# ScalarE takes the rescaling and the first jump of the third layer's weights, the page copies wait for the adapter rows, and four engines' start is put in a new order

## The chip, the cores and the metric

The kernel runs on one core of one Trainium2 chip. The metric is the device time of one execution in microseconds; of several runs the median is taken.

## What is computed

Four layers add to the residual x (8 sequences of 128 tokens, 512 features). The first two are a matrix product with bias plus a low-rank adapter chosen by an id for each sequence; the third has a weight matrix that is rounded to a code book given at run time; the fourth is attention with 32 query heads, 8 key heads and a paged cache.

```python
x = x + x @ W0.T + b0 + (x @ A0[ids0].T) @ B0[ids0].T
x = x + x @ W1.T + b1 + 2 * (x @ A1[ids1]) @ B1[ids1]
delta = lora_B @ lora_A * 0.5                      # third layer, W2 is 512 x 512
normalized = (W2 + delta) / exp(scale_log)         # a scale for each row and group of 128 columns
quantized = cb[searchsorted(thresholds, normalized)]
x = x + x @ ((quantized - normalized + normalized) * scale + delta).T
q, k, v = x @ Wq.T, x @ Wk.T, x @ Wv.T             # q and k: rms norm, rope
keys, values = pages of the cache by block_table (16 pages of 32), then k, v of x
x = x + softmax(q @ keys.T / sqrt(128), masked by cache_seqlens) @ values @ Wo.T
```

## The kernel before

Every large product is taken in three matmuls of fp32r parts: an operand is split into a high half, which ScalarE copies (`*_high`), and a low half, the rest, which VectorE or GpSimd subtracts (`*_low`). Each engine runs its own queue in an order written out by hand; semaphores join them.

**Layers 0 to 2.** x is held turned, 4 chunks of 128 features by 1024 tokens, in two halves of 512 tokens. `first_chunks(c)` and `chunk(g, o)` are the base products of half g (g = 0, 1 layer 0; 2, 3 layer 1; 4, 5 layer 2), output chunk o. `adapters(l)` turns the gathered adapter rows, `hidden(g)` and `adapter(g, o)` are the two low-rank products. Behind the last `adapter(g, o)` of a half ScalarE takes `rows_high(g, o)` and VectorE `rows_low(g, o)`. The adapter rows come by an indirect DMA of GpSimd (L355, L357), which needs the row numbers and stands behind `scales()` (L389) in GpSimd's queue.

**The third layer's weights** are made in four row blocks k beside that: TensorE makes delta (`lora_delta`), ScalarE halves it, GpSimd's `normalise(k)` adds it to the weights (L396), multiplies by the reciprocal scales (L398) and adds the identity to delta (L401). Its first call waits for `scales_known()` of VectorE (L1256). GpSimd's `thresholds(k)` makes four of seven indicators (L412), VectorE's `own_indicators(k)` the other three (L1344), and `sum_jumps` adds up all seven in a bank of PSUM (`code`): the first as a multiply-add (L1324), three more (L1329), three plain adds (L1334). `quantised(k)` (L1351), `scaled(k)` (L1358), then `weff(k)` on TensorE (L937) turns the block, and ScalarE and VectorE split it.

**Attention** runs over 64 units (8 key heads by 8 sequences), in a loop of periods j = 2 to 65 that holds pieces of units j - 2 to j + 3. What of units 0 to 2 comes ahead of the loop is interleaved by hand with `chunk(5, o)`, with `last_high`/`last_low` (layer 2's result) and with `turn_rows`/`rows_out` (it is turned back to rows). For a unit: `project_kv`, `project_q`, squares, norm and rope (`rope_k`, `rope_q`, `q_sum`), `turn_k`, `turn_q`, `score(u, h)` for 4 heads, `mask_max` (L1400), `softmax`, `turn_probs` (L1025), `attend`, `output`. `k_load(u)` (L56) and `v_load(u)` (L62) are DMAs in ScalarE's queue.

**SP's queue.** It issues the input loads, then copies the pages that the block table names, one DMA each (L51, `pages_of`), in order of sequence, 16 for each. Between them stand the head weights' load (L297), the stores of layer 2's split result (`x_store`, L244), the mask loads (`mask_load(u)`, L261, which waits for all masked scores of unit u - 2), the reloads of x (L255) and of weights (L267). From the stores on 12 pages are copied a period, up to period 5. `k_load(u)` waits for all 16 pages of sequence u.

Of the kernel before, what the change touches and what calls it, by code (L numbers as in the profile page):

```python
# [12 lines left out]
ACT = mybir.ActivationFunctionType  # L13
ALU = mybir.AluOpType
# [50 lines left out]
def program(nc, x_t, ids0, ids1, codebook, table, lens, w0_t, b0, a0, bm0, w1_t, b1, a1, bm1,  # L65
# [4 lines left out]
    with ExitStack() as ctx:  # L70
# [109 lines left out]
        def row_bank(b):  # L180
# [7 lines left out]
            delta_done normed pool_step over_done over_own rescaled coded weff_done weff_hi mask_done mask_step mask_sent  # L188
# [48 lines left out]
        def _(sp):  # L237
# [36 lines left out]
            for c in range(C):  # L274
                sp.dma_start(xs[:, c, 0:HALF], x_t[c * P:(c + 1) * P, 0:HALF]).then_inc(S[f"ld_x0{c}"], 16)
                if c == 1:
                    sp.dma_start(ids_i[:, 0, :], ids0.partition_broadcast(P)).then_inc(S["ld_ids"], 16)
                    sp.dma_start(ids_i[:, 1, :], ids1.partition_broadcast(P)).then_inc(S["ld_ids"], 16)
                if c == 3:
                    sp.dma_start(cb_raw[:, :], codebook.partition_broadcast(P)).then_inc(S["ld_cb"], 16)  # L280
# [11 lines left out]
            sp.wait_ge(S["ld_table"], 16)  # L292
            pages_of(0)
# [37 lines left out]
        def _(pool):  # L331
# [59 lines left out]
            def normalise(k):  # L391
                if k == 0:
                    pool.wait_ge(S["ld_w2"], 16)
                    pool.wait_ge(S["scale_known"], 1)
                pool.wait_ge(S["delta_done"], k + 1)
                link(pool.tensor_tensor(w2n[:, k, :], w2n[:, k, :], delta[:, k, :], ALU.add))  # L396
                per_group = rscale[:, k * GROUPS:(k + 1) * GROUPS].unsqueeze(2).broadcast_to([P, GROUPS, DM // GROUPS])
                pool.tensor_tensor(by_group(w2n[:, k, :]), by_group(w2n[:, k, :]), per_group, ALU.mult)\  # L398
                    .then_inc(S["rescaled"], 1)
# [88 lines left out]
            normalise(1)  # L488
            normalise(2)
            thresholds(1)  # L490
            thresholds(2)
            normalise(3)
            angles()
            thresholds(3)
# [9 lines left out]
            normal(0)  # L504
            v_low(0)
            k_low(0)
            q_sum(0)
            q_scales(0)
            v_low(1)
            normal(1)  # L510
            k_low(1)
            q_sum(1)
# [12 lines left out]
        def _(act):  # L525
# [12 lines left out]
            def adapter_a_high(layer):  # L538
                act.wait_ge(S["misc_done"], JOB[f"TA{layer}"] + 1)
                copy(ah[:, layer, :, :].rearrange("p c r -> p (c r)"), misc_bank).then_inc(S["ad_hi"], 1)  # L540

# [176 lines left out]
            x_high(0)  # L718
            w0_in_high(0)
            x_high(1)  # L720
            w0_in_high(1)
            x_high(2)
            x_high(3)
            delta_half(0)
            w0_in_high(2)
            x1_high(0)
            x1_high(1)
            delta_half(1)
            x1_high(2)
            w0_in_high(3)  # L730
# [955 lines left out]
```

## Time and profile before

| | us |
|---|---|
| median of 3 runs | 1200.44 (1198.55 to 1200.86) |
| the profiled execution | 1200.27 |
| its span | 1198.5 |
| TensorE busy | 1173.6 |
| VectorE busy | 976.6 |
| ScalarE busy | 829.0 |
| GpSimd busy | 562.5 |

The span is the profiled part of one execution, and 1.8 us of its time lie around it. Busy time is a sum over instructions. A timeline row gives the start, the time taken, engine, line, operation, output from inputs and count, and in brackets how long the engine sat idle ahead of it and what ended that. "SPq" and "ACTq" are an engine's DMA issues. A row with a count over 1 joins neighbours, from the start of the first to the end of the last. Matmuls are pipelined: one that takes 0.39 us follows the one ahead of it by 0.23.

### The profile page before, as it was taken

The page shows a single profiled execution, that of the slowest core. Times are in us where ns is not written, and L with a number is a line of the kernel's source. Part 1 is how long each engine was busy: PE and PEld are TensorE (multiplying, and loading weights), DVE is VectorE, ACT ScalarE, POOL GpSimd, SP SyncE. Part 2 cuts the span into 40 slices and gives each one's busy share as a digit, 9 for nine tenths or more (in the row PEclk, how much of TensorE's full clock was granted, in tenths as well). Part 3 has the DMA queues.
Part 4 walks back from the last instruction along what each step waited for, and adds up shares of the span by engine and source line. Part 5 has one row for each costly group of instructions (what it writes and reads, how often), then busy time and mean ns, then how long its engine had stood idle before and what let it go on. Part 6 is the DMA issues. An engine that isn't in the chain of part 4 may idle for free.

```text
span 1198.5 us, 22283 instructions
## 1 busy us (share of the span) xinstructions
PE 1173.6 (98%) x6848; PEld 1030.4 (86%) x6848; DVE 976.6 (81%) x2023; ACT 829.0 (69%) x2257; POOL 562.5 (47%) x658
## 2 busy tenths in 40 slices
PE   6999999999999999999999999999999999999997
PEld 4877888888888888888888888888888888888886
DVE  6795687788888888888888888888888888888886
ACT  4235876677777777777777777777777777777674
POOL 3996344444544444444444445444454444543330
PEclk8999999999999999999999999999999999999999
DMA  8868998533333433334332343323333233332410
GB/s 296 298 202 238 257 291 284 149 110 100 104 77 107 110 98 103 78 109 111 97 104 77 110 111 94 105 77 111 110 93 102 82 110 109 94 99 72 107 45 36
DMA packets 209544, 151.87 MB, mean 127 GB/s; under 512 B 139705, under 2 KB 178890, under 8 KB 207378
## 3 DMA queue, kind: packets, MB, share of 16 engines
q1 hardware_dynamic: 42514, 114.52, 28.9%
q10 hardware_dynamic: 166464, 34.61, 14.0%
q0 software_dynamic: 448, 1.32, 0.3%
q8 instruction: 56, 0.92, 0.3%
q14 instruction: 62, 0.51, 0.1%
HBM read 144.11 MB, written 39.86 MB: 153 GB/s over the span
## 4 chain that ended last, share of the span: by engine, by line
PE 86%; SPq 5%; DVE 2%; issue 2%; DMA 2%; ACT 1%; POOL 0%; ACTq 0%; DVEq 0%
PE pt L1025 11%; PE sc L859 6%; PE sc L860 6%; PE sc L861 6%; PE py L859 6%; PE py L861 6%; PE py L860 6%; PE pq L861 5%; PE pq L859 5%; PE pq L860 5%; PE po L859 5%; PE po L861 5%; PE po L860 5%; SPq L51 2%; PE pkv L861 2%; PE pkv L860 2%
## 5 line engine op out<-in xcount | busy, mean ns | idle before, releaser
L527 ACT ACTIVATE ph<-pt 128x512 fp32r<-128x512 f32 x320 | 190.1, 594 | 101.4 <-PE py L861 69.7
L1185 DVE TENSOR_TENSOR pl<-pt,ph 128x512 fp32r<-128x512 f32 x320 | 218.5, 684 | 45.7 <-ACT ph L527 45.5
L1475 DVE SCALAR_TENSOR_TENSOR acc<-po,inv_total,acc 128x512 f32<-128x512 f32 x253 | 189.5, 749 | 17.4 <-issue 16.8
L859 PE MATMUL sc<-kh,qh 128*128 128x320 f32 x512 | 163.8, 320 | 2.3 <-DVE mx L1400 1.8
L425 POOL TENSOR_SCALAR k_mean<-sums 128x1 f32<-128x1 f32 x64 | 12.2, 191 | 317.5 <-ACT squares L634 317.4
L860 PE MATMUL sc<-kl,qh 128*128 128x320 f32 x512 | 158.7, 310 | 0.0
L861 PE MATMUL sc<-kh,ql 128*128 128x320 f32 x512 | 158.2, 309 | 0.0
L1400 DVE CUSTOM_DVE_ANT_0 w_first<-sc,mask_u 128x640 f32<-128x640 f32 x128 | 104.6, 817 | 48.4 <-PE sc L861 47.5
L1400 DVE CUSTOM_DVE_ANT_0 probs<-sc,mask_u 128x640 f32<-128x640 f32 x128 | 104.6, 817 | 48.2 <-PE sc L861 47.3
L681 ACT ACTIVATE w_first<-w_first,shift,q_scale 128x640 f32<-128x640 f32 x128 | 118.2, 923 | 4.3
L681 ACT ACTIVATE probs<-probs,shift,q_scale 128x640 f32<-128x640 f32 x128 | 118.2, 923 | 4.2
L446 POOL TENSOR_TENSOR w_first<-w_first 128x512 f32<-128x512 f32 x64 | 83.4, 1303 | 80.3 <-DVE w_first L1416 80.2
L457 POOL TENSOR_TENSOR vl<-v_raw,vh 128x512 fp32r<-128x512 f32 x64 | 83.5, 1304 | 79.4 <-ACT vh L527 79.4
L859 PE MATMUL pq<-w_half,x_unit 128*128 128x512 f32 x256 | 111.1, 434 | 0.4 <-DVE ql L1185 0.4
L451 POOL TENSOR_TENSOR kl<-k_raw,kh 128x512 fp32r<-128x512 f32 x64 | 83.3, 1301 | 48.9 <-ACT kh L527 48.9
L859 PE MATMUL py<-ph,vh 128*128 128x512 f32 x256 | 106.1, 414 | 0.0
L859 PE MATMUL po<-w_half,oh 128*128 128x512 f32 x253 | 104.8, 414 | 0.7 <-DVE ol L1185 0.7
L859 PEld LDWEIGHTS sc<-kh,qh 128*128 128x128 f32 x512 | 96.6, 189 | 8.4 <-DVE mx L1400 2.6
L860 PEld LDWEIGHTS sc<-kl,qh 128*128 128x128 f32 x512 | 96.7, 189 | 5.3
L861 PE MATMUL pq<-w_half,x_unit 128*128 128x512 f32 x256 | 100.8, 394 | 0.0
L464 POOL TENSOR_TENSOR w_half<-w_raw_u,w_half 128x640 fp32r<-128x640 f32 x56 | 88.7, 1584 | 25.0 <-ACT w_half L527 25.0
L861 PE MATMUL py<-ph,vl 128*128 128x512 f32 x256 | 100.3, 392 | 0.0
(279 smaller groups left out, 3326.1 us busy)
## 6 DMA issues: line engine op xcount, KB each, us to landing
kv_batch<-in_pages SPq DMA_DIRECT2D x128, 256.0 KB, 4.0
x_unit<-x_parts SPq DMA_DIRECT2D x62, 512.0 KB, 4.4
w_raw_u<-in_w_units SPq DMA_DIRECT2D x56, 320.0 KB, 4.9
k_raw<-kv_batch ACTq DMA_DIRECT2D x64, 256.0 KB, 3.6
v_raw<-kv_batch ACTq DMA_DIRECT2D x64, 256.0 KB, 2.8
mask_u<-mask_rows SPq DMA_DIRECT2D x64, 256.0 KB, 3.3
x_parts<-parts SPq DMA_DIRECT2D x6, 512.0 KB, 5.6
w_first<-in_w_units SPq DMA_DIRECT2D x1, 2560.0 KB, 10.9
```

Source lines behind the costliest of these rows:

```text
L446: pool.tensor_tensor(qr[:, :, :], q1[:, :, :], q2[:, :, :], ALU.add).then_inc(S["q_roped"], 1)
L457: pool.tensor_tensor(vl[:, u % 2, :, :], v_raw[:, :, :], vh[:, u % 2, :, :], ALU.subtract)\
L464: pool.tensor_tensor(w[:, 1, w_cols(n)], w_raw_u[:, :], w[:, 0, w_cols(n)], ALU.subtract)\
L527: return act.activation(dst, src, ACT.Copy, **kw)
L681: act.activation(probs[p][:, h, :], probs[p][:, h, :], ACT.Exp, bias=shift[:, p, h:h + 1], scale=q_scale[:, p, h:h + 1], accum_out=total[: ...
L859: pe.matmul(bank, hi, mhi, start=first, stop=False)
L860: pe.matmul(bank, hi, mlo, start=False, stop=False)
L861: return pe.matmul(bank, lo, mhi, start=False, stop=last)
L1025: mm = pe.transpose(pt[:, k % 2, h * T:(h + 1) * T], probs[u % 2][:, h, n * P:(n + 1) * P], ident[:, :])
L1185: return dve.tensor_tensor(dst, src, hi, ALU.subtract)
L1400: dve.tensor_tensor_reduce(out=probs[p][:, h, :].rearrange("p (s k) -> p s k", s=2), in0=sc[:, :, 0:KH], in1=mask_u[:, p, :].rearrange("p ...
L1475: dve.scalar_tensor_tensor(out=acc[:, u % B, :], in0=out_bank(u, h)[:, :], scalar=inv_total[:, u % 2, h:h + 1], in1=acc[:, u % B, :], op0= ...
```

## The change

- **ScalarE** gets `rescaled(k)`, which multiplies a row block by its reciprocal scales in four pieces of 128 columns and gives the semaphore `rescaled`, and `first_jump(k)`, the first of the seven steps of a sum, as an activation with scale and bias.
- **GpSimd's** `normalise(k)` is left with the sum (new semaphore `summed`) and the identity, and waits for no scale; **VectorE's** `sum_jumps(k, 0, 4)` starts with its second step.
- **SP** issues the ids and the code book behind the four input chunks, and waits for layer 0's adapter rows (`ld_adapt0`) ahead of the first page copy.
- **TensorE's** `hidden(0)` gets a wait of its own for all four split input chunks (`x_lo`).
- The orders of ScalarE, VectorE, TensorE and GpSimd ahead of the loop are new. The loop itself is as it was.

```diff
-                if c == 1:
-                    sp.dma_start(ids_i[:, 0, :], ids0.partition_broadcast(P)).then_inc(S["ld_ids"], 16)
...
             sp.wait_ge(S["ld_table"], 16)
+            sp.wait_ge(S["ld_adapt0"], 32)
             pages_of(0)
...
             def normalise(k):
                 if k == 0:
                     pool.wait_ge(S["ld_w2"], 16)
-                    pool.wait_ge(S["scale_known"], 1)
                 pool.wait_ge(S["delta_done"], k + 1)
-                link(pool.tensor_tensor(w2n[:, k, :], w2n[:, k, :], delta[:, k, :], ALU.add))
-                per_group = rscale[:, k * GROUPS:(k + 1) * GROUPS].unsqueeze(2).broadcast_to([P, GROUPS, DM // GROUPS])
-                pool.tensor_tensor(by_group(w2n[:, k, :]), by_group(w2n[:, k, :]), per_group, ALU.mult)\
-                    .then_inc(S["rescaled"], 1)
+                pool.tensor_tensor(w2n[:, k, :], w2n[:, k, :], delta[:, k, :], ALU.add).then_inc(S["summed"], 1)
+                pool.wait_ge(S["summed"], k + 1)
...
+            def rescaled(k):
+                act.wait_ge(S["summed"], k + 1)
+                act.wait_ge(S["scale_known"], 1)
+                for g in range(GROUPS):
+                    cols = w2n[:, k, g * (DM // GROUPS):(g + 1) * (DM // GROUPS)]
+                    last = copy(cols, cols, scale=rscale[:, k * GROUPS + g:k * GROUPS + g + 1])
+                last.then_inc(S["rescaled"], 1)
+
+            def first_jump(k):
+                act.wait_ge(S["codes_known"], 1)
+                act.wait_ge(S["delta_done"], C)
+                wait(act, "weff_done", k)
+                act.wait_ge(S["over_done"], OVER_POOL * k + 1)
+                act.activation(code, over[k % 2][:, 0, :], ACT.Identity, bias=cb[:, 0:1], scale=jump[:, 0:1])\
+                    .then_inc(S["coded"], 1)
```

The new orders where the prediction speaks of them, each as it stands in the changed kernel:

```python
# ScalarE, start
x_high(0); x_high(1); w0_in_high(0); w0_in_high(1); delta_half(0); delta_half(1); x_high(2); delta_half(2)
...
w1_high(1); w1_high(2); rescaled(0); adapter_b_high(1); first_jump(0); hidden_high(0)
rows_high(0, 0); rows_high(0, 1); rows_high(0, 2); w1_high(3); hidden_high(1); rescaled(1)
adapter_a_high(1); rows_high(0, 3); rows_high(1, 0); rows_high(1, 1); rescaled(2)
rows_high(1, 2); rows_high(1, 3); first_jump(1); rescaled(3); hidden_high(2); first_jump(2)
...
w0_high(0); weff_high(3); first_keys(); first_high(0); w0_high(1); w0_high(2); v_load(0); w0_high(3)
...
rows_out(0); k_high(0); q_squares(0); new_k_high(0); k_load(1); k_squares(1); v_new_high(1); v_load(1)
rows_out(1); q_high(0); rows_out(2); v_high(1); last_high(1, 0); new_k_high(1); rows_out(3); k_high(1)
q_squares(1); last_high(1, 1); k_squares(2); last_high(1, 2); k_load(2); q_high(1); v_new_high(2)
last_high(1, 3); softmax(0, 0); softmax(0, 1); softmax(0, 2); softmax(0, 3); new_k_high(2); k_high(2)
p_high(0, 0); q_squares(2); v_load(2); rows_out(4); softmax(1, 0); p_high(0, 1)
# GpSimd
normalise(1); thresholds(1); normalise(2); normalise(3); thresholds(2); thresholds(3); angles(); rope_tables()
...
normal(0); q_sum(0); v_low(0); k_low(0); q_scales(0); normal(1); k_low(1); v_low(1); q_sum(1)
# TensorE
chunk(5, 0); project_kv(0); project_q(0, 0, C); chunk(5, 1); turn_rows(0); turn_k(0); chunk(5, 2)
project_kv(1); turn_q(0); turn_rows(1); turn_rows(2); chunk(5, 3); project_q(1, 0, 2); turn_k(1)
turn_rows(3); project_q(1, 2, 3); project_q(1, 3, C); score(0, 0); project_kv(2); score(0, 1); turn_q(1)
score(0, 2); score(0, 3); project_q(2, 0, 2); turn_k(2); project_q(2, 2, 3); project_q(2, 3, C)
score(1, 0); turn_probs(0, 0); turn_rows(4); score(1, 1); attend(0, 0); turn_rows(5)
# VectorE
mask_max(0, 1); q_low(1); v_new_low(2); mask_max(0, 2); rope_k(2); last_low(1, 2); last_low(1, 3); mask_max(0, 3)
```

## Rows read from the trace of the kernel before

**Rows 1.** Part 1 of the page: busy time, share of the span, instructions.

```profile
PE 1173.6 (98%) x6848; PEld 1030.4 (86%) x6848; DVE 976.6 (81%) x2023; ACT 829.0 (69%) x2257; POOL 562.5 (47%) x658
```

**Rows 2.** Waits of TensorE, 0 to 300 us: total, times, longest.

```profile
PE pq L882 <- DMA acc<-in_bm,row_i: 4.3, 1, 4.3
PE sc L859 <- DVE mx L1400: 1.8, 2, 1.2
PE pq L937 <- DVE w_split L1185: 1.6, 1, 1.6
PE pt L1025 <- ACT w_first L681: 1.5, 1, 1.5
```

**Rows 3.** Timeline of TensorE: start, us, instruction, idle ahead of it.

```profile
23.03 1.09 PE L882 MATMUL pq<-ident,acc 128*128 128x128 f32 x4 [4.33 <-DMA acc<-in_bm,row_i]
...
27.33 0.63 PE L861 MATMUL pt<-parts,w_split 128*128 128x512 f32 x1
...
28.75 0.39 PE L860 MATMUL pq<-parts,ah 128*128 128x512 f32 x1
...
96.44 0.66 PE L937 MATMUL pq<-ident,delta 128*128 128x128 f32 x4 [1.62 <-DVE w_split L1185]
...
146.15 0.28 PE L859 MATMUL pkv<-w_half,x_unit 128*128 128x256 f32 x1
```

**Rows 4.** Stretch of 80 to 90 us: length, each engine's busy time, clock, DMA.

```profile
80.00:90.00 10.00, 8.90 (x41) 7.38 (x42) 9.69 (x17) 1.50 (x4) 10.00 (x14) 1.00 0.71 211
```

**Rows 5.** Timeline of SP's DMA issues.

```profile
15.30 20.05 SPq L51 DMA_DIRECT2D kv_batch<-in_pages  x16
...
147.07 0.42 SPq L261 DMA_DIRECT2D mask_u<-mask_rows  x1
```

**Rows 6.** Waits of SP's queue, 60 to 140 us.

```profile
SPq L244 <- DVE x_unit L1185: 4.3, 1, 4.3
...
SPq L244 <- DVE parts L1185: 3.2, 1, 3.2
SPq L261 <- DVE mx L1400: 2.4, 1, 2.4
```

**Rows 7.** Timeline of ScalarE and its DMA issues.

```profile
112.25 0.37 ACTq L56 DMA_DIRECT2D k_raw<-kv_batch  x1
112.71 2.72 ACTq L62 DMA_DIRECT2D v_raw<-kv_batch  x1
...
119.46 0.63 ACT L527 ACTIVATE vh<-v_raw 128x512 fp32r<-128x512 f32 x1 [1.70 <-DMA v_raw<-kv_batch]
...
217.88 0.29 ACT L527 ACTIVATE shift<-mx,q_neg 128x1 f32<-128x1 f32 x1 [3.81 <-DMA kv_batch<-in_pages]
```

**Rows 8.** Timeline of GpSimd.

```profile
11.07 2.94 POOL L389 TENSOR_TENSOR scale<-euler,slog 128x16 f32<-128x16 f32 x1 [5.95 <-DMA slog<-in_scale_log]
...
28.39 1.28 POOL L396 TENSOR_TENSOR acc<-acc,delta 128x512 f32<-128x512 f32 x1 [11.81 <-issue]
```

**Rows 9.** The chain that ended last: start, us, what it went through.

```profile
15.60 7.29 DMA acc<-in_bm,row_i
```

**Rows 10.** Issue of layer 1's weights, and its time to landing.

```profile
7.97 0.68 SPq L285 DMA_DIRECT2D w_raw<-in_w_t  x1
...
w_raw<-in_w_t SPq DMA_DIRECT2D x1, 1024.0 KB, 13.0
```

**Rows 11.** Timeline of VectorE.

```profile
28.00 0.25 DVE L1256 RECIPROCAL rscale<-scale 128x16 f32<-128x16 f32 x1
```

**Rows 12.** Groups of instructions, 0 to 100 us: busy us, mean ns, idle before.

```profile
L398 POOL TENSOR_TENSOR acc<-acc,rscale 128x512 f32<-128x512 f32 x4 | 4.2, 1055 | 0.3
...
L1324 DVE TENSOR_SCALAR pkv<-over,jump,cb 128x512 f32<-128x512 f32 x2 | 1.6, 802 | 0.0
```

**Rows 13.** Timeline of ScalarE, the copy of the turned keys.

```profile
115.48 0.28 ACT L527 ACTIVATE kh<-pkv 128x128 fp32r<-128x128 f32 x1 [4.68 <-issue]
```

**Rows 14.** Part 5 of the page, the sum of the turned queries.

```profile
L446 POOL TENSOR_TENSOR w_first<-w_first 128x512 f32<-128x512 f32 x64 | 83.4, 1303 | 80.3 <-DVE w_first L1416 80.2
```

## What the change does to the time: the prediction

> **What bounds the kernel now.** I read the page's busy line first: TensorE is busy 98% of the span [rows 1], so only the time in which it stands still can be won. The page's slices then show that nearly all of that lies in the first fifth, and the diff touches nothing of the loop over units 2 to 65. Next I read whom TensorE waited for in the first 300 us [rows 2], and looked up each wait in the order of time: 4.3 us for the adapter rows at 18.7 to 23.0 us, 1.6 us at 94.8 for the last block of the third layer's weights, 1.8 us in two pieces for masked maxima, 1.5 us at 217.8 for the probabilities of unit 5. The long first wait has a second price: the same matmul takes 0.63 us behind it and 0.39 us from 28 us on [rows 3], which is the clock granted at its lower level (1.2 GHz) and then at its upper one (2.4 GHz).
>
> Two chains stand behind these waits. VectorE is busy 9.7 of 10 us between 80 and 90 us [rows 4], and the last weight block leaves it. The page copies run in one string through SP's queue, 1.25 us each (16 in 20.05), from 15.3 us on [rows 5]; its pauses are mostly waits for something computed [rows 6]. The landing of unit 7's pages at its end makes ScalarE wait 3.8 us, until 217.9 [rows 7], and this is TensorE's 1.5 us. So what the kernel gains early has to be gained by the string of copies too, or is lost at 218 us.
>
> Every time of the changed kernel below is an estimate, worked out queue by queue from the durations of before.
>
> **Part 1: start and gather.** ScalarE and VectorE now split two input chunks before the first weights. The first split weights come after one more copy of each engine, I estimate 1.1 us later (8.4 us for 7.3). That costs nothing by itself: TensorE waited 4.3 us for the gather behind this work. With its new order TensorE ends its work ahead of the adapters at about 20.5. The gather is issued when it was, since GpSimd makes it behind the scales, which end at 14.0 [rows 8]. It landed at 22.9 [rows 9]. Without the copies, which began at 15.3, what is left to move is the inputs already queued; the last of them, layer 1's weights, landed at 21.0 (7.97 + 13.0) [rows 10]. I take the landing at 20.3, with bounds of 19 and 22.9. TensorE then goes on at 20.6, not 23.0, and without a break long enough to lower the clock: some 9 matmul slots at 0.43 become 0.23, 2.0 us. Together 4.4 us.
>
> The Trainium skill, "DMA: Bandwidth & Descriptors", section "Queues, rings and completion order", says that each DMA engine takes packets from the queues in turn. By it the copies, standing in SP's queue behind the input loads, took no turn from the gather while those loads lasted, and holding them back would bring it forward by no more than about one microsecond. That is rival 3.
>
> **Part 2: the third layer's weights.** GpSimd's first rescaling began at 28.4 [rows 8], because VectorE's reciprocal of the scales came at 28.0 [rows 11]. The sum of weights and delta no longer waits for it and can run at 17.3. Removed: four rescalings of 1.055 us on GpSimd and four first jumps of 0.80 us, with their link 0.9, on VectorE [rows 12]. Added on ScalarE: 16 copies of 128 columns, no more than the 0.28 us of a 128x128 copy [rows 13], mostly overlapped, say 0.8 us a block, and four of 0.6: 5.6 us on an engine with room at this stage. The price of a copy from SBUF with a scale from a column is not shown; I bound the pieces by nothing and by 0.28 us each (0 to 1.1 a block), and no end of that moves the sum by over 1 us, as only block 1's thresholds (38.8) wait for it directly.
>
> But ScalarE takes its queue in order. Rescaling block 1 stands behind three row chunks that wait for the first layer's end (35.0 us), so GpSimd idles from 34 to 38.8; block 2 stands behind the rows of layer 0's second half, and its thresholds start at 51.3, where they were. VectorE idles 2.8 us ahead of its first row chunk (33.1 to 35.9). From there it has no pause: with 3 steps for 4 in each sum I follow it to the last block's weights at 92.2. TensorE arrives 89.5 and goes on at 92.2 to 92.3 instead of 96.44 [rows 3]. **Gain up to here: 4.2 us**, not the 7 that parts 1 and 2 would allow.
>
> **Part 3: the start of the attention.** GpSimd's split of the first projection weights waits for ScalarE's copies, which stand behind the last weight block (92.9). The chain on GpSimd thus ends at 106.4 with the first key norm, about 3.2 us early. But now the sum of the turned queries (1.30 us, [rows 14]) stands ahead of the value and key splits, and loading the keys of unit 1 waits for those: 113.1 for 112.25 [rows 7]. The load of its values came at 112.71 and held ScalarE's queue for 2.72 us, while the load ahead of it took 0.37; I read this as the price of the second of two loads close behind each other. The two instructions now put between them take 0.6 us, so the value load ends at 116.3 and its data land at 120.3 (4.0 us later, as before). ScalarE's copy of these values waits for that, 0.8 us later than its 119.46 [rows 7]. The first high half of the queries now stands behind the value load, at 117.3.
>
> From there I followed the four queues by the durations of before. TensorE stands still: 1.2 us before the projection of unit 1 (query low half at 118.0), 1.2 before its first scores (they wait for four row copies, the last behind the value copy), 1.2 before turning unit 1's queries (GpSimd sums them behind two splits now), 1.6 before the fourth scores of unit 0 (the mask of the third stands behind a query split and a value split on VectorE), 1.2 before the first probabilities (they stand ahead of the rows), and 1.8 in small pieces, the largest 1.0 where the second transposed probabilities stand behind squares, rows and a softmax on ScalarE. That is 8.2, where the kernel before waits 2.0 from here to the loop (1.8 and bits, [rows 2]); 6.2 more, less 0.6 by which my bookkeeping of TensorE's work differs from the trace in this stretch. The loop starts -4.2 + 5.6 = 1.4 us later than the 146.15 of before [rows 3].
>
> **Part 4: the string of copies.** It starts at about 20.9 for 15.3. Its waits of 4.3 and 3.2 us for split rows [rows 6] take that up, so it is 3.2 early when it sends the first half. The wait for the fourth mask of unit 0 (2.4) grows to about 5, leaving it 0.8 early; then the mask load of unit 3 waits for the last mask of unit 1, at 148.3, and starts at 148.4 for 147.07 [rows 5]. Behind it the string is unbroken up to unit 7's pages. It ends 1.3 late; TensorE's wait of 1.5 us there stays as it is.
>
> **Sum.** The profiled execution took 1200.27 us with a span of 1198.5; the median of the runs is 1200.44, so 0.2 us apart. 1200.27 + 1.3 = **1201.6 us**.
>
> **Rivals.** *1, faster.* The waits of part 3 are an estimate of order on four queues; a load of values that holds the queue 0.4 us instead of 2.7, or row copies that come in time, takes out several at once. For it: the same work waits 2.0 us before. Against it: each wait named hangs on an instruction that now really stands later. The gain then is not 4.2 + 1.5 but what the string allows: its pauses 4.3 + 3.2 + 2.4 = 9.9 less the 4.5 by which it starts later is 5.4, so 1194.9 at best, 1197 half way. *2, slower.* ScalarE runs without a pause from the value copy of unit 1 to the first softmaxes, so each microsecond by which those values land later than 120.3 is one of the total. The copies of unit 4's pages start 3 us earlier beside this load. Were the landing 6.7 us from the end of the issue, as it was from its start (112.71 to 119.43), it adds 2.7: 1204.3. It decides from 1.1 us on. *3, the copies did not slow the gather.* For it: the inputs ahead of them lasted until 21.0 anyway. The rows then land at 21.9, TensorE idles 1.4 us more, VectorE's chain starts as much later: 1201.6 + 1.4 = 1203.0. It is how the Trainium skill, "DMA: Bandwidth & Descriptors", section "Queues, rings and completion order", has the queues share the engines.
>
> **How the numbers follow.** A measurement of this kernel can tell about 0.2%, 2.4 us. The forecast has 0.50, with its own range of 1199.5 to 1203.7 (0.38 same, 0.12 slower); rival 1 has 0.26, rival 2 0.13 (slower), rival 3 0.11 (0.07 same, 0.04 slower). That makes faster 0.26, same 0.45, slower 0.29. The range takes in half of rival 1 and nearly all of 2: 1196.2 to 1204.5.
>
> **What would show it.** Part 1: transposes of the adapter rows at 20.6 and 0.39 us matmuls behind them. Part 2: first rescaling near 25, last weight block on TensorE at 92. Part 3: the value load of unit 1 again over 2 us, its copy at 120.3, the fourth scores of unit 0 near 130, the loop's first projection at 147.5. Part 4: mask load of unit 3 at 148.4, ScalarE's wait at 218 about as long. If the loop starts before 144, rival 1 is right; if the adapter transposes start after 21.7, rival 3.

## The result, and the profile after

| | before | after |
|---|---|---|
| median of 6 runs, us | 1200.04 (1198.55 to 1202.26) | 1204.53 (1202.44 to 1205.34) |
| the profiled execution | 1200.27 | 1203.54 |
| its span | 1198.5 | 1201.8 |

The ratio of after to before is 1.0027, 95% interval 1.0017 to 1.0038: slower, by 3.2 us. The two medians of the table lie 4.5 us apart and the profiled executions 3.3, so the size of the loss is known to about a microsecond. The median is at the upper edge of the range (1204.5), not at the likeliest value.

The page's busy line shows the same work as [rows 1]: TensorE is busy 1174.0 us for 1173.6, so nearly all of the 3.3 us by which the span grew is time in which it stands still. Two changes cancel in this sum: up to the last weight block TensorE is busy 79.4 us for 81.8, as its clock stays up, and from there to the loop 50.6 for 47.7.

```profile
PE 1174.0 (98%) x6848; PEld 1029.5 (86%) x6848; DVE 969.0 (81%) x2019; ACT 836.4 (70%) x2277; POOL 558.3 (46%) x654
```

Waits of TensorE, 0 to 300 us, beside [rows 2]. The first line, which [rows 2] leaves out (there it is 7.3, 1, 7.3), is nearly all the wait for the first split weights: TensorE starts at 8.95 for 7.33, 1.6 us later, where 1.1 were forecast.

```profile
PE sc L881 <- DVE w_split L1209: 9.6, 2, 9.0
PE pq L881 <- DVE ql L1209: 2.4, 1, 2.4
PE sc L881 <- DVE mx L1417: 2.2, 4, 0.9
PE pq L904 <- DMA acc<-in_bm,row_i: 1.9, 1, 1.9
PE pt L1049 <- ACT w_first L695: 1.6, 1, 1.6
PE pkv L881 <- DVE kl L1209: 0.9, 1, 0.9
```

Timeline of TensorE, beside [rows 3]:

```profile
22.87 0.63 PE L904 MATMUL pq<-ident,acc 128*128 128x128 f32 x4 [1.92 <-DMA acc<-in_bm,row_i]
...
25.12 0.39 PE L882 MATMUL sc<-parts,w_split 128*128 128x512 f32 x1
...
92.26 0.63 PE L961 MATMUL pq<-ident,delta 128*128 128x128 f32 x4 [0.66 <-DVE delta L1375]
...
119.88 0.50 PE L881 MATMUL pq<-w_half,x_unit 128*128 128x512 f32 x1 [2.43 <-DVE ql L1209]
...
149.60 0.28 PE L881 MATMUL pkv<-w_half,x_unit 128*128 128x256 f32 x1
```

The last weight block is reached at 92.26 for 96.44, 4.2 us early. The loop starts at 149.60 for 146.15, 3.45 late. So 7.6 us are lost between the two. The view by stretches says in what: length, busy time of TensorE (first figure), granted clock (third figure from the end). First the stretch from the last weight block to the loop, then the part behind the 2.43 us break.

```profile
92.26:149.60 57.34, 50.61 (x276) 42.34 (x277) 26.83 (x66) 38.85 (x106) 28.92 (x32) 0.97 0.87 260
...
120.00:122.00 2.00, 2.00 (x9) 1.69 (x10) 0.95 (x5) 1.27 (x3) 0.00 (x0) 0.84 0.99 347
122.00:124.00 2.00, 2.00 (x8) 1.71 (x7) 0.00 (x0) 1.61 (x4) 0.13 (x1) 0.50 0.81 240
124.00:126.00 2.00, 1.94 (x9) 1.44 (x8) 0.90 (x2) 0.00 (x0) 2.00 (x2) 0.81 0.54 180
```

The same stretch of the kernel before:

```profile
96.44:146.15 49.71, 47.67 (x275) 41.28 (x276) 26.83 (x66) 37.07 (x104) 25.64 (x30) 1.00 0.88 255
```

Idle time grew from 49.71 - 47.67 = 2.0 to 57.34 - 50.61 = 6.7 us, and the same matmuls took 2.9 us longer. Of these, 1.6 are the clock, which stood at its lower level (1.2 GHz) around 122 to 124 us (e7 below is the kernel without that); what the other 1.3 are is open.

Timeline of SP's DMA issues, beside [rows 5]. With L244 are the stores, with L261 the mask loads, with L255 the reloads of x:

```profile
23.79 20.06 SPq L51 DMA_DIRECT2D kv_batch<-in_pages  x16
...
107.09 0.89 SPq L244 DMA_DIRECT2D x_parts<-x_unit  x2
108.16 2.92 SPq L244 DMA_DIRECT2D x_parts<-parts  x2
111.13 3.34 SPq L261 DMA_DIRECT2D mask_u<-mask_rows  x1
118.30 0.33 SPq L255 DMA_DIRECT2D x_unit<-x_parts  x1
...
150.66 0.32 SPq L261 DMA_DIRECT2D mask_u<-mask_rows  x1
```

Waits of SP's queue, 60 to 140 us, beside [rows 6]:

```profile
SPq L252 <- DMA x_parts<-parts: 3.8, 1, 3.8
SPq L261 <- DVE mx L1417: 0.4, 1, 0.4
```

[rows 6] leaves out one line of the kernel before, 3.5 us at L252, where SP waits for its stores to land. The copies start 8.5 us late (23.79 for 15.30), and the pauses of 4.3, 3.2 and 2.4 us for computed data are used up. Unit 3's mask load goes out at 150.66 for 147.07, and ScalarE's wait for unit 7's pages ends at 221.12 for 217.88 (timeline of ScalarE, beside [rows 7]):

```profile
113.96 4.01 ACTq L62 DMA_DIRECT2D v_raw<-kv_batch  x1
...
118.51 0.59 ACT L524 ACTIVATE qh<-pq 128x512 fp32r<-128x512 f32 x1
...
120.73 0.63 ACT L524 ACTIVATE vh<-v_raw 128x512 fp32r<-128x512 f32 x1 [1.14 <-DMA v_raw<-kv_batch]
...
221.12 0.29 ACT L524 ACTIVATE shift<-mx,q_neg 128x1 f32<-128x1 f32 x1 [3.93 <-DMA kv_batch<-in_pages]
```

### The profile page after: what moved, and what is told of

It is laid out like the page before. It is cut to its first block, busy times and chain, and to the rows that moved or that the text cites. A ratio compares the mean times of both kernels' runs of the same rounds, so it can differ in the third digit from the quotient of the medians.

```text
span 1201.8 us, 22303 instructions
## 1 busy us (share of the span) xinstructions
PE 1174.0 (98%) x6848; PEld 1029.5 (86%) x6848; DVE 969.0 (81%) x2019; ACT 836.4 (70%) x2277; POOL 558.3 (46%) x654
## 4 chain that ended last, share of the span: by engine, by line
PE 86%; SPq 5%; DVE 2%; issue 2%; ACT 2%; DMA 2%; POOL 0%; ACTq 0%; DVEq 0%
PE pt L1049 11%; PE sc L881 6%; PE sc L882 6%; PE sc L883 6%; PE py L881 6%; PE py L883 6%; PE py L882 6%; PE pq L881 5%; PE pq L883 5%; PE pq L882 5%; PE po L881 5%; PE po L883 5%; PE po L882 5%; PE pkv L883 2%; PE pkv L881 2%
## 5 line engine op out<-in xcount | busy, mean ns | idle before, releaser
L1492 DVE SCALAR_TENSOR_TENSOR acc<-po,inv_total,acc 128x512 f32<-128x512 f32 x253 | 189.4, 748 | 17.4 <-issue 16.8
L881 PE MATMUL pq<-w_half,x_unit 128*128 128x512 f32 x256 | 111.7, 436 | 2.4 <-DVE ql L1209 2.4
L883 PE MATMUL pq<-w_half,x_unit 128*128 128x512 f32 x256 | 101.2, 395 | 0.0
L882 PE MATMUL pq<-w_half,x_unit 128*128 128x512 f32 x256 | 100.6, 393 | 0.0
```

The costliest lines, as they stand in the source:

```text
L881: pe.matmul(bank, hi, mhi, start=first, stop=False)
L882: pe.matmul(bank, hi, mlo, start=False, stop=False)
L883: return pe.matmul(bank, lo, mhi, start=False, stop=last)
L1492: dve.scalar_tensor_tensor(out=acc[:, u % B, :], in0=out_bank(u, h)[:, :], scalar=inv_total[:, u % 2, h:h + 1], in1=acc[:, u % B, :], op0= ...
```

## The experiments

**A two by two: the wait and the order of the attention's start.** The change falls into the part up to the last weight block (kept in these three), the four engines' order behind it, and SP's wait. e1 takes the order back (two pieces of the edit; it is all four engines' order up to the loop):

```diff
-            w0_high(0); weff_high(3); first_keys(); first_high(0); w0_high(1); w0_high(2); v_load(0)
+            w0_high(0); w0_high(1); w0_high(2); weff_high(3); first_high(0)
...
-            normal(0); q_sum(0); v_low(0); k_low(0); q_scales(0)
+            normal(0); v_low(0); k_low(0); q_sum(0); q_scales(0)
```

> The changed kernel with the order of the kernel before from the split of the first projection weights to the loop, on all four engines; the weights part, the start and the wait of the page copies stay changed. Theory A (the new order of the attention start costs what the rest wins): TensorE's waits between 97 us and the loop fall from about 8 us to about 2 us, so its work is ready some 4 us earlier than in the kernel before; but the string of page copies still starts 8.5 us later (23.8 for 15.3), and its pauses of 9.9 us can take up only that, so the time comes to 1199 to 1201. Theory B (the late copies are the loss): nothing changes in the end, 1203.5 to 1204.5.

e2 also drops the wait, and e3 drops only the wait:

```diff
-            sp.wait_ge(S["ld_adapt0"], 32)
```

> As the first, and the page copies don't wait for the adapter rows. Theory A: the string starts at about 16 us again, is early at every pause, and lets the 4 us through: 1196 to 1197.5, faster than both kernels; the gather lands no later than 23.5 us. Theory B: the kernel before less the weights' share, 1199 to 1200. If holding the copies back did bring the gather forward, it lands after 24 us here and TensorE starts the adapters later by as much.

> The changed kernel without the wait of the page copies and nothing else. Theory A: the loop still starts near 149.7 us, since ScalarE's order sets it, and the mask load of unit 3 waits for the last mask of unit 1 as before: 1202.5 to 1204. Theory B: the string starts 8 us earlier, nothing of it stands beside the loads of unit 1, and the time comes to 1200 or less.

| | new order | before's order |
|---|---|---|
| with the wait | after: 1204.53, ratio 1.0027 | e1: 1202.68, 1.0011 (1.0002 to 1.0020) |
| without | e3: 1202.75, 1.0018 (1.0006 to 1.0030) | e2: 1200.84, 0.9996 (0.9987 to 1.0005) |

By the medians the order costs 1.9 us and the wait 1.8, together the 3.7 us from e2 to after. By the ratios it is 0.16% for the order with the wait and 0.22% without, and 0.09% for the wait with the new order and 0.15% with before's, each with 0.1% or more of uncertainty. So the order is clear of noise without the wait and barely with it, the wait barely with before's order and not with the new one. That the two simply add up fits, but isn't shown. Neither theory had e1's or e2's time: 1202.68 lies between the 1199 to 1201 of A and the 1203.5 of B, and 1200.84 is above the 1199 to 1200 of B. e3 is in the range of its theory A.

Without both the kernel is as fast as before, though its loop starts 2.6 us earlier. From e2's timelines of TensorE and ScalarE:

```profile
143.56 0.28 PE L879 MATMUL pkv<-w_half,x_unit 128*128 128x256 f32 x1
```

```profile
218.56 0.29 ACT L522 ACTIVATE shift<-mx,q_neg 128x1 f32<-128x1 f32 x1 [5.38 <-DMA kv_batch<-in_pages]
```

The lead is gone at 218 us, where the wait for unit 7's pages has grown from 3.81 to 5.38 us. The changed start itself delays the string here: the copies begin at 16.76 for 15.30, and the head weights' load, which waits for layer 1's split weights, stops them for 4.4 us, for 1.3 before (waits of SP's queue). The first mask load goes out at 103.69 for 99.74.

```profile
SPq L295 <- DVE w_split L1207: 4.4, 1, 4.4
```

e2 also shows what SP's wait buys in the changed kernel: nothing. With the copies going from 16.76 on, the second gather took 6.2 us from its issue to its landing, for 6.1 with the wait, and the transposes of the adapter rows began at 22.63, for 22.87.

**The wait alone**, put into the kernel before.

```diff
             sp.wait_ge(S["ld_table"], 16)
+            sp.wait_ge(S["ld_adapt0"], 32)
```

> The kernel before with the wait of the page copies for the adapter rows and nothing else. Theory C: the gather, issued as ever, lands at 21.5 to 22 for 22.9, so holding back is worth about 1 us there and not 2.6. The string of copies starts 6 to 7 us later; its pauses take most of that up, its end comes 0 to 2 us later: 1200 to 1202, no gain. If the copies really slowed the gather by 2.6 us, it lands near 20.3.

1202.9, ratio 1.0019 (1.0006 to 1.0032), above the 1200 to 1202 expected. The profiled execution took 1201.35, so its trace shows 1.1 us of a loss that is 2.3 by the ratio. The gather, with the page copies out of its way (some six by 22.9 us), landed in 6.29 us for 7.29 [rows 9] (the chain that ended last):

```profile
15.69 6.29 DMA acc<-in_bm,row_i
```

It came 0.9 us earlier (21.98 for 22.89), and the copies started at 23.03 for 15.30. SP's queue shows what that does, with the computing as before:

```profile
106.67 0.89 SPq L244 DMA_DIRECT2D x_parts<-x_unit  x2
107.60 2.94 SPq L244 DMA_DIRECT2D x_parts<-parts  x2
110.59 3.23 SPq L261 DMA_DIRECT2D mask_u<-mask_rows  x1
116.99 0.33 SPq L255 DMA_DIRECT2D x_unit<-x_parts  x1
```

Stores and mask load, spread over the pauses before, now go out in one burst. There the two stores (2.94 us) and the mask load (3.23) hold the queue for more than twice as long as their 1.35 and 1.27 us in the kernel before, and the reload of x has to wait 3.1 us for them to land (3.5 before), so their lateness is passed on. It goes out 2.2 us late (114.83 before), the mask load of unit 3 at 148.25, 1.2 late. The burst recurs in other kernels: where the second pair of stores goes out at once behind the first (after, e1, e2, e4, e6) it takes 2.85 to 3.15 us, 0.5 and 1.5 us behind it (e7, e5) 2.26 and 2.04, and 2.8 us or more behind it (before, e3, e8 to e12) 1.35 to 1.41.

**The order, piece by piece.** e4 moves the load of unit 1's values behind the copies it held up, e5 puts the ids and the code book back between the input chunks, e7 puts two splits of GpSimd ahead of the query sum.

```diff
-            k_squares(1); v_new_high(1); v_load(1); rows_out(1); q_high(0)
+            k_squares(1); v_new_high(1); rows_out(1); q_high(0); v_load(1)
```

> The changed kernel with ScalarE's load of unit 1's values behind the first row copy and the high half of the first queries, not ahead of them. Theory A: the load still holds the queue for about 3 to 4 us, but TensorE gets the low half of the queries near 116 us instead of 119.8: its wait of 2.4 us and the slow clock behind it go. The values then land about 1 us later, so ScalarE's later work is no earlier and the loop starts only 0 to 1.5 us earlier: 1202.5 to 1204. Theory B: no change, 1204.5.

1205.07, ratio 1.0028 (1.0013 to 1.0043), as the changed kernel (theory B). TensorE's wait of 2.4 us for the low half of the queries went, and one of 2.98 us at 123.35 for ScalarE's row copies stood in its place; the loop started at 149.66.

```diff
-            sp.dma_start(ids_i[:, 0, :], ...); sp.dma_start(ids_i[:, 1, :], ...); sp.dma_start(cb_raw[:, :], ...)
+                if c == 1:
+                    sp.dma_start(ids_i[:, 0, :], ...); sp.dma_start(ids_i[:, 1, :], ...)
```

> The changed kernel with the loads of the ids and of the code book back between the input chunks. Theory C (the late ids made the gather late, and took back what holding the copies won): the row numbers are known before the scales, the gather is issued at 14.2 us again for 15.2 and 16.6, and lands near 21.8 for 22.8; the adapters start 1 us earlier, and so does the last weight block. The time falls by no more than 1 us, as the attention start takes it. If holding the copies wins nothing, the gather lands near 22.8 here too.

One execution, 1204.08. The second gather was issued at 15.51 for 16.60 and TensorE no longer waited for it, but the last weight block came at 93.20, 0.9 later, and the loop at 149.46. The first 50 us show why: in this execution the clock was granted at 0.93 on average, and TensorE's work took 40.64 us where after's took 37.84.

```profile
0.00:50.00 50.00, 40.64 (x148) 30.13 (x149) 30.29 (x77) 21.27 (x40) 28.77 (x35) 0.93 0.78 245
```

The ids are not the reason: the profiled executions of e1, e3, e8 and e12, with after's order of the inputs, have 0.93 there as well, and those of after, e2, e4, e7, e10 and e11 have 1.00. So what early ids are worth is left open by this run.

```diff
-            q_sum(0); v_low(0); k_low(0)
+            v_low(0); k_low(0); q_sum(0)
```

> The changed kernel with GpSimd's sum of unit 0's turned queries behind the value and key splits again. Theory A: loading unit 1's keys comes 1.3 us earlier (112.1 for 113.35), and with it the end of the value load, the landing of the values and all of ScalarE's work behind: the loop starts 0.5 to 1.3 us earlier than 149.7. If only the queue's occupation by the stores of SP sets the end of the value load (117.97), nothing moves.

One execution, 1201.13, 2.4 us below the profiled one of after. The keys of unit 1 are loaded at 111.65 for 113.35, the value load goes out at 113.64 and holds ScalarE for 2.11 us, TensorE has no break of 2.4 us, and the clock stays up. The loop starts at 147.26, 2.3 us earlier for the 0.5 to 1.3 expected. The stretch from the last weight block to the loop is 2.1 us shorter than after's:

```profile
92.00:147.26 55.26, 49.02 (x276) 40.88 (x276) 27.12 (x66) 38.81 (x106) 29.01 (x32) 1.00 0.90 269
```

Idle time is 6.2 us for 6.7, busy time 49.0 for 50.6: most of what this one move gains is the clock. With a single execution the 2.4 us themselves are no firmer than the spread of after's runs (2.9 us); the two stretches are.

**SP's queue.** If the string of copies eats the lead, page copies taken forward should free it. e8 is e2 with the head weights' load behind the second sequence's pages (the string no longer stops there) and four page copies more in period 0; e9 is the same edit in the kernel before.

```diff
-        PAGES_BY = [4 * NPP, 76, 80, 92, 104, 116, B * NPP]
+        PAGES_BY = [4 * NPP, 80, 84, 96, 108, 120, B * NPP]
...
+            pages_of(1)
             sp.wait_ge(S["w1_lo"], C)
             sp.wait_ge(S["wl_lo"], C)
...
-            pages_of(1)
```

> The second kernel of before (old order of the attention start, no wait of the copies) with the load of the head weights behind the copies of unit 1, and 16 instead of 12 pages copied ahead of the mask load of unit 2, so that each later share ends 4 pages earlier. Theory S (the string of copies, not TensorE, set its 1200.8): the loop starts at 143.5 again, ScalarE waits for no page near 218, TensorE's wait of 3.1 us there goes: 1197 to 1198.5, faster than both. If the time stays at 1200 to 1201, something else takes the 2.6 us.

> The kernel before with the head weights' load behind the second sequence's pages and with 4 pages taken out of the periods and put 4 earlier, nothing else. It tells how much of the win of e8_more_pages_early is the string of copies alone. Theory A (the changed start of layers 0 to 2 is worth what it gains up to the loop, once the string of copies lets it through): here the loop starts at 146.1 as before, TensorE's 1.5 us at 218 go, and nothing more can be won: 1198.8 at best, 1199.5 if the load of the first weights of the loop comes late as it did there. Rival B (the win of e8_more_pages_early came from the string alone, the earlier loop start was worth nothing): this kernel is as fast as that one or faster, 1199.2 or less, and TensorE's wait at 218 is gone.

e8: 1199.23, ratio 0.9987 (0.9976 to 0.9997), the only kernel here whose interval lies wholly below 1. ScalarE's wait for pages near 218 us is gone, as theory S had it, but the time is above its 1197 to 1198.5. e9: 1205.02, ratio 1.0031 (1.0019 to 1.0043), which neither theory expected. Both profiled executions are the slowest of their kernel (1202.54 and 1206.87), so their waits may be longer than in the median execution. From e9's timeline of SP:

```profile
104.64 0.80 SPq L244 DMA_DIRECT2D x_parts<-x_unit  x2
...
115.97 19.81 SPq L51 DMA_DIRECT2D kv_batch<-in_pages  x16
...
150.95 0.42 SPq L261 DMA_DIRECT2D mask_u<-mask_rows  x1
```

Copies taken forward lengthened the pause ahead of the stores from 4.3 to 6.1 us, since these wait for layer 2's splits; the four more copies of period 0 then pushed all behind them back by 3.9 us (150.95 for 147.07), and what stood behind them came late: ScalarE waited 5.89 us for the loop's first weights and 5.22 for keys, TensorE 2.94 us at 160.18 and 2.88 at 219.57. In e8 the splits come 3.3 us earlier (stores at 101.29), and so does everything behind them. With one and the same edit of the queue the changed start is worth 1205.0 - 1199.2 = 5.8 us by the medians, 5.3 by the ratios; with the queue as it was it is worth nothing (e2).

In e8 ScalarE waits 5.45 us for the loop's first weights, TensorE 2.50 at 156.54. e10 issues them ahead of the four stores; e11 gives the changed kernel e7's order and e10's queue.

```diff
                 if j == 1:
+                    w_load(0)
                     sp.wait_ge(S["xl_new"], 6 * C)
...
-                w_load(j - 1)
+                if j > 1:
+                    w_load(j - 1)
```

> e8_more_pages_early with one issue moved: the load of the loop's first weights (w_raw_u) goes out ahead of the four stores of layer 2's second half, near 133 us for 147.28. Theory A: ScalarE's wait of 5.45 us at 153.3 and TensorE's of 2.50 us at 156.5 go, and with them the low clock behind; the loop starts at 142.9 as there. The kernel before takes 1200.27 - 146.15 - 1.5 = 1052.6 us from the loop's start without its wait at 218; 142.9 + 1052.6 = 1195.5. Expected 1195.5 to 1197.0, the fastest of all. Rival B (another wait takes the place of it, the loop's early start is eaten by whatever is late next): 1199 as before the move, with a new wait of 2 us or more between 150 and 300 us.

> The changed kernel with the value and key splits of unit 0 ahead of the query sum on GpSimd (as in e7_keys_first), without SP's wait for the adapter rows, with the head load and the pages as in e8_more_pages_early and the load of the loop's first weights ahead of the stores. Its loop should start near 146.5 (147.3 with the wait, 0.9 less without as e3_no_wait against the changed kernel). Theory A: 146.5 + 1052.6 = 1199.1, slower than e10_unit_weights_early by the 3.6 us that the new order of the attention's start costs. Rival B (the order of the attention's start matters less once the copies are out of the way): within 1 us of e10_unit_weights_early.

e10: 1199.49, ratio 0.9992 (0.9982 to 1.0002), no better than e8, as rival B had it: the wait for weights moved on by a unit, to 5.95 us at 169.76, and TensorE's with it:

```profile
172.99 0.69 PE L881 MATMUL py<-ph,vh 128*128 128x512 f32 x1 [3.00 <-DVE pl L1209]
```

e11: 1205.84, ratio 1.0048 (1.0031 to 1.0064), 6.3 us slower than e10 where 3.6 were expected. Its loop started at 147.35 for 142.11, and the second pair of stores waited 7.2 us for its splits (108.58 for 103.70), so the mask load of unit 3 went out at 153.19. The new order loses on both sides.

e12 is e10 with each later weights load amid the pages:

```diff
                     for n in range(PAGES_BY[j], PAGES_BY[j + 1]):
+                        if j > 1 and n == PAGES_BY[j] + 7:
+                            w_load(j - 1)
                         pages_of(n // NPP, n % NPP, n % NPP + 1)
```

> e10_unit_weights_early with one thing moved: in the periods that copy 12 pages, the load of the next unit's weights goes out behind the seventh page of its period, not behind the twelfth and the reload of x. The first such load is then issued near 158 us for 163.97 and lands near 164, when ScalarE asks for it. Theory C (SP's queue is full from the mask load of unit 3 to the last page, so what stands late in it is a question of its order, and the loop's early start counts as soon as no issue that TensorE needs stands behind pages that it doesn't): ScalarE's wait of 5.95 us at 169.8 shrinks to under 3, TensorE's 3.00 us at 173.0 goes and with it the low clock of the five us behind (some 1.5 us); the pages come half a us later, the wait of 0.68 us for them at 214.7 grows to 1.2 at most. 1199.5 - 3.0 - 1.5 = 1195.0, up to 1197.0 if smaller waits remain; faster than the kernel before by 0.3 to 0.4%. Rival D (the queue's work, not its order, sets the time: whatever is taken forward makes another issue late by as much): TensorE waits 2 us or more elsewhere between 150 and 225 us, for pages, keys or a mask, and the time stays at 1199 to 1200.

1199.74, ratio 0.9989 (0.9978 to 1.0000), the outcome of rival D. No wait for weights is left, and the wait for pages is back, longer than in any kernel above (timeline of ScalarE):

```profile
214.89 0.29 ACT L526 ACTIVATE shift<-mx,q_neg 128x1 f32<-128x1 f32 x1 [5.70 <-DMA kv_batch<-in_pages]
```

TensorE stands still 3.4 us for it. But the wait ends 3.0 us earlier than in the kernel before (214.89 for 217.88), so in this execution the string passed a lead of 3.0 us on, and the queue's work alone doesn't explain the time. What took the lead back is the clock behind TensorE's long break, which from 216 to 222 us stood at its lower level:

```profile
218.00:220.00 2.00, 2.00 (x7) 1.61 (x6) 1.97 (x4) 1.97 (x6) 1.82 (x2) 0.50 0.01 4
220.00:222.00 2.00, 2.00 (x8) 1.81 (x8) 0.02 (x1) 1.00 (x2) 1.33 (x2) 0.50 0.00 0
```

Behind the wait e12 needs 983.4 us to the end of its span where the kernel before needs 980.6. Its timeline of SP shows why the break is so long:

```profile
148.03 0.42 SPq L261 DMA_DIRECT2D mask_u<-mask_rows  x1
...
164.99 0.42 SPq L261 DMA_DIRECT2D mask_u<-mask_rows  x1
```

A period of SP with 12 pages takes 164.99 - 148.03 = 17.0 us (16.8 and 17.3 the next two), a period of TensorE 16.7 (ScalarE's copies of the new values, at 162.93, 179.61 and 196.29). The queue can't catch up before its pages are through, so the earlier TensorE starts the loop, the longer it stands ahead of the last pages.

## Why the prediction was wrong in size

The sign of the sum was right and its size was not: 1.3 us forecast, 3.3 measured. From kernel to kernel one reading carries this. In those with before's order of SP's queue, where ScalarE's wait for unit 7's pages ends, the rest of the span follows by a constant:

| | mask load of unit 3 | wait for pages ends | rest of the span |
|---|---|---|---|
| before | 147.07 | 217.88 | 980.6 |
| after | 150.66 | 221.12 | 980.7 |
| e6 | 148.25 | 218.94 | 980.7 |
| e7 | 148.56 | 218.67 | 980.7 |
| e4 | 150.72 | 221.21 | 980.8 |
| e2 | 146.64 | 218.56 | 982.3 |
| e1 | 149.02 | 220.05 | 982.4 |
| e3 | 149.90 | 220.45 | 982.3 |

(The last three lost 1.6 us to the clock behind this wait, as the last section shows; their profiled executions lie 1.4 to 1.8 us over their medians, so most of their executions may not have. e5, with 981.8, had a lower clock at its very end.) So in these kernels the time is that of SP's string, as the prediction had it, plus what the clock costs behind the wait, and in after the string went 3.6 us late where 1.3 were forecast. It does not hold for e8 to e12: e8 and e9 have no wait for pages there, in e10 and e11 it is 0.7 and 0.6 us and no longer what TensorE waits for, and e12 is told above.

**Part 1.** Transposes at 22.87, not 20.6: the failed step is the landing of the gather, taken at 20.3. Three terms were off. The ids came behind the four input chunks, so the second gather was issued at 16.60 for 15.60. The copies had cost it only 1.0 us of its 7.29 (6.29 in e6), and in the changed kernel, where they begin later, nothing (e2). And the inputs that were to leave the way free at 21.0 lasted longer: layer 1's weights landed at 23.05, and TensorE waited 0.6 us more for their split (the chain that ended last).

```profile
7.23 15.82 DMA w_raw<-in_w_t
```

Their time to landing is 15.6 in e2, without the wait, but 13.4 in e5, with the ids back, and 13.0 before; so the place of the ids and the code book goes with it, by a mechanism that is left open.

The clock was right (0.39 us matmuls from 25.1 us on), but with luck: of the eleven profiled executions with the changed start five (e1, e3, e5, e8, e12) show it at its lower level from 18 to 24 us, though TensorE had stood still for no longer than 0.7 us since its first matmul. They reach the transposes at 24.7 to 25.0 and the last weight block at 93.2 to 93.5.

The rows came later than 21.7, as rival 3 has it, and its premise is shown by e6. Its price agrees too. In the six executions at full clock the transposes begin between 22.41 and 23.01 and the last weight block between 91.78 and 92.38, in the same order and as far apart, so what delays the first delays the second. (Layer 1's weights land just behind the gather in all six and move with it; which of the two sets the pace is not shown.) The Trainium skill, "DMA: Bandwidth & Descriptors", section "Queues, rings and completion order", has queues share the engines in turn; with that the 0.9 us of e6 agree.

**Part 2.** 92.2 to 92.3 forecast, 92.26 measured, and that is luck: two errors of about 3 us cancel. VectorE's first row chunk came 2.9 us late, behind a pause of the length forecast (timeline of VectorE):

```profile
38.81 0.75 DVE L1337 SCALAR_TENSOR_TENSOR parts<-sc,bias,parts 128x512 fp32r<-128x512 f32 x1 [2.81 <-ACT parts L581]
```

From there to the end of the last block's scaled weights it needed 53.3 us (38.81 to 92.11) and not the 56.3 forecast (35.9 to 92.2), with 2.1 us of pauses where none were forecast. So VectorE's work in this stretch was taken 5 us too long. Before that the first scaled copies came at 28.24, not near 25, the second block's thresholds at 42.23, not 38.8, and the third's at 54.65, not 51.3 (52.32 in the kernel before, which the prediction read as 51.3). A block of four copies took 1.27 us, above the 0.8 assumed and the bound of 1.1 (groups of ScalarE, 20 to 80 us):

```profile
L524 ACT ACTIVATE acc<-acc,rscale 128x128 f32<-128x128 f32 x16 | 5.1, 393 | 0.0
```

**Part 3.** The value load was to hold ScalarE 2.7 us, to 116.3; it went out at 113.96 and held it 4.01, to 117.97. That is the first mis-sized term. The queries' high half followed at 118.51 and not 117.3, and TensorE's break became 2.43 us for 1.2. The second is what the break cost behind it: behind 2.43 us the clock fell, which adds 1.6 us (50.6 for e7's 49.0). Idle time was over-estimated, 4.7 us more than before against 6.2 forecast; busy time was taken 0.6 us shorter, and is 2.9 longer. Together 7.6 for 5.6. That the idle time comes near is in part luck: of the six pieces, the 1.2 us ahead of the first scores and the 1.2 ahead of turning unit 1's queries did not occur, and 0.9 at 126.80 behind the low half of the keys was not forecast. e7 shows that the two terms hang on one line of GpSimd's order; e4 that moving the load without it only changes which wait is last. Why the loads hold the queue as long as they do is left open: `k_load` and `v_load` of unit 1 took 3.2 us together before, 4.6 after, 2.9 to 5.4 in the others.

**Part 4.** The failed step is the start of the copies (23.79 for 20.9) and, more, the bookkeeping of the pauses: I let 7.5 us of them take up the delay and had the string early. (The prediction's own figures make it 7.5 - 5.6 = 1.9 us early there and not 3.2. The 1.3 between them match the stop of 1.3 us ahead of the head weights' load in the kernel before, which the prediction doesn't name and which did fall away.) But the stores held back went out in one burst with the mask load, and the two took 3.6 us longer to issue than before, and the reload of x then waited for them: 118.30 for 114.83. From there the string alone would bring the mask load of unit 3 some 2.7 us late; late masks add 0.9 in two waits. With the new order and no SP wait (e3) it goes out at 149.90, held by masks for 3.4 us; with the wait and before's order (e1) at 149.02, held by masks for 0.4; with both at 150.66. Two causes of nearly equal lateness stood behind one number.

**The rivals.** Rival 1 fell: what it asks for, a loop that starts before 144, came with before's order (e2, 143.56), and even there the string sent unit 3's mask load only 0.4 us earlier. Rival 2 names nearly the measured time, 1204.3, by another mechanism: unit 1's values landed 6.8 us from the start of their issue, as before, at 120.73 for the 120.3 forecast. The 0.4 us is not what was lost. Rival 3 had the landing and its mechanism right. That its 1203.0 is near the profiled 1203.5 is luck all the same: at the last weight block the error of part 2 had taken its 1.4 us back, and what was lost was lost behind it.

## What to carry to other kernels

When one queue issues transfers with hardly a pause for a fifth of the kernel, look at it as at an engine: compare the time of its period with that of the bounding engine, and count a gain only if the queue has room to pass it on. Pauses in such a queue are no reserve if they also kept its issues apart: those held back in them go out in a burst and cost more. Judge a break of TensorE with what follows: the clock behind it can cost as much as the break. Before holding one transfer back for another, see that they meet at all: here the gather took as long beside the copies as without them (6.2 and 6.1 us), and the wait bought nothing. And a forecast time that comes in, as 92.26 did, says little until the times on the way to it have come in too.

## What the runs showed of the hardware that was not expected

Issuing a transfer costs very different times. A mask load of 256 KB takes 0.32 to 3.34 us, a value load of the same size 0.37 to 4.98 us, longest where other transfers were queued close by. A page copy takes 1.24 us of SP's time (14.83 for 12), but of this the DMA's own instruction is only 0.50. In the rest the line above it, L50 of `copy_page` (`value_load`), fetches the page's number into a register, and short register instructions stand between. One page in the chain of e6:

```profile
24.49 0.50 SPq L51
...
25.03 0.26 SPq L50
25.33 0.15 SPq L50
...
25.75 0.50 SPq L51
```

The Trainium skill, "DMA: Bandwidth & Descriptors", section "Issuing engines are not separate DMA queues", calls the time to start a DMA "usually small relative to the DMA itself". For the page copies the trace agrees, 0.50 us of 3.8 to the landing; for after's value load it does not, 4.01 us of 6.7. So some 9 of the 17 us of SP's period (12 times 0.74) go into page numbers and registers and not into issuing. Whether fetching them ahead, or leaving some pages to another engine's queue, would free the string was not tried.

At the wait for unit 7's pages TensorE's breaks of 1.26, 1.51, 1.64 and 1.89 us (e6, before, after, e4) were followed by the full clock, those of 1.92, 2.14 and 3.09 us (e3, e1, e2) by about 3 us at the lower level. That is the 1.6 us between the two constants of the table above. It is no rule of length, though: behind e9's break of 2.88 us, up to 219.57, and behind after's own of 1.92 us at 22.87, the clock stayed full. e1, by stretches:

```profile
220.00:222.00 2.00, 0.55 (x5) 0.55 (x6) 0.57 (x2) 1.91 (x7) 0.19 (x1) 1.00 0.90 315
222.00:224.00 2.00, 2.00 (x9) 1.71 (x8) 1.96 (x8) 1.97 (x5) 1.83 (x2) 0.51 0.75 131
224.00:226.00 2.00, 2.00 (x9) 1.71 (x8) 1.18 (x2) 1.97 (x6) 1.56 (x1) 0.64 0.05 9
```
